# Layer 0 of a two-layer block: half of its attention values made between the expert tiles, their low parts by TensorE, and the value bias added at the turned contexts

## The diff under test

- The bias of the values is no longer a product of two rows. It is added to the turned contexts, as the bias operand of ScalarE's copy (softmax weights sum to one).
- 16 of the 32 units are made early, the other 16 between expert tiles 1 and 18. Twelve units stood between the row maxima before, four do now.
- The low part of an early unit is made in PSUM: TensorE subtracts the high part (a product with minus the identity), and ScalarE copies the rest out. Late units get theirs from VectorE. GpSimd makes none.
- The product of the expert bias takes 128 rows (64 of them zeros) in place of 64.
- The bias of the residual is put into PSUM ahead of the product that it belongs to, where GpSimd had added it to the input. The low parts of the token records go from GpSimd to VectorE, in four blocks.
- GpSimd prepares the expert bias later; buffers of sorted x and of y are shorter (6 for 8 tiles, 4 for 8); the sorted rows come in three loads (8, 24 and 8 tiles) in place of two.

```diff
-V_EARLY = 18
+V_AT_ONCE, V_TOTALS, V_RANKS, V_MAXIMA, V_EARLY = 5, 8, 10, 12, 16
+V_BANKS = [(5 if _u < V_MAXIMA else 0, 6, 7)[_u % 3] if _u < V_EARLY else 7 for _u in range(2 * NT)]
+V_MAXIMA_AT = (2, 8, 14, 20)
+V_TILES = (1, 2, 3, 4, 5, 6, 7, 9, 10, 11, 12, 13, 15, 16, 17, 18)
...
-        PAIRS, LOADS, OWNERS, RING, YS, LATE, HB = TILES // 2, (0, 8, TILES), 8, 4, 8, 2, 3
+        PAIRS, LOADS, OWNERS, RING, XS, YS, LATE, HB = TILES // 2, (0, 8, 32, TILES), 8, 4, 3, 4, 2, 3
...
@@ TensorE
-                    out = bank(V_BANKS[u % 2])
-                    ge(pe, v_high, min(u - 1, V_EARLY))
-                    ge(pe, v_late, u - 1 - V_EARLY)
+                    out = bank(V_BANKS[u])
+                    if V_BANKS[u] in V_BANKS[:u]:
+                        pe.wait_ge(v_low, u - V_BANKS[:u][::-1].index(V_BANKS[u]))
...
                     pe.matmul(out, x_high, blk(wv_part[1], half), start=False, stop=False)
-                    pe.matmul(out, x_low, blk(wv_part[0], half), start=False, stop=False)
-                    pe.matmul(out, all_ones[:, :], blk(v_bias, half), start=False, stop=True).then_inc(v_mm, 1)
+                    pe.matmul(out, x_low, blk(wv_part[0], half), start=False, stop=True).then_inc(v_mm, 1)
+                    if 0 < u < V_EARLY:
+                        rest_of_values(u - 1)
+
+            def rest_of_values(u):
+                if u == 0:
+                    pe.wait_ge(minus_set, 2)
+                pe.wait_ge(v_high, u + 1)
+                pe.matmul(by_head(bank(V_BANKS[u])), minus16[:, :], value(u, 0), start=False, stop=True,
+                          skip_group_check=True).then_inc(v_rest, 1)
...
             for i in range(2 * EARLY):
                 half_of_maximum(i)
-                if V_EARLY + 2 + i < VALUE_UNITS:
-                    units_of_values(V_EARLY + 2 + i, V_EARLY + 3 + i)
-            pe.wait_ge(added, BASE_ADDED + NB)
+                if i in V_MAXIMA_AT:
+                    u = V_MAXIMA + V_MAXIMA_AT.index(i)
+                    units_of_values(u, u + 1)
...
-                pe.matmul(h_bank(j), b1[0:64, w], owner_of_row[0:64, :], start=True, stop=False, skip_group_check=True)
+                pe.matmul(h_bank(j), b1_rows[:, w], owner_rows[:, :], start=True, stop=False, skip_group_check=True)
...
                 if j in SECOND_HEAD_AT:
+                    pe.wait_ge(v_low, V_EARLY + sum(t < j for t in V_TILES))
                     projection(1, SECOND_HEAD_AT[j])
+                if j in V_TILES:
+                    ge(pe, proj_done, NB + sum(t < j for t in SECOND_HEAD_AT))
+                    units_of_values(V_EARLY + V_TILES.index(j), V_EARLY + V_TILES.index(j) + 1)
@@ ScalarE
-                    act.activation(ctxT[:, :], job_bank(j), ACT.Copy).then_inc(job_done, 1)
+                    act.activation(ctxT[:, :], job_bank(j), ACT.Identity, bias=K.col(C_BV + i)).then_inc(job_done, 1)
...
-                    if u < V_EARLY:
-                        ge(act, v_low, u - V_RING + 1)
-                        act.activation(blk(v32, u % V_RING), src, ACT.Copy)
-                    act.activation(value(u, 0), by_head(src), ACT.Copy).then_inc(v_high, 1)
+                    act.activation(value(u, 0), by_head(bank(V_BANKS[u])), ACT.Copy).then_inc(v_high, 1)
+                    if 0 < u < V_EARLY:
+                        rest_of_values(u - 1)
+
+            def rest_of_values(u):
+                act.wait_ge(v_rest, u + 1)
+                act.activation(value(u, HD + 1), by_head(bank(V_BANKS[u])), ACT.Copy).then_inc(v_low, 1)
@@ GpSimd
-            for b in range(NB):
-                pool.wait_ge(xn_turned, TPB * (b + 1))
-                pool.tensor_tensor(tokens(x0, b), tokens(yT, b), spread(bias_row, TPB), ALU.add).then_inc(x0_ready, 1)
...
-            units_of_values(0, 4)
             expert_weights(2)
-            units_of_values(4, 10)
-            pool.wait_ge(x_split, 1)
-            pool.tensor_tensor(record_low[0], tokens(x1), record_high[0], ALU.subtract).then_inc(x_split, 1)
             expert_weights(3)
-            units_of_values(10, V_EARLY)
             pool.wait_ge(empty_step, EMPTY_SET + 16)
             pool.wait_ge(x_second, 16)
             pool.wait_ge(sorter.sem, Sorter.SLOTS)
...
@@ VectorE
+            for b in range(NB):
+                dve.wait_ge(x_split, b + 1)
+                dve.tensor_tensor(record_low[0][:, b * TPB:(b + 1) * TPB, :], tokens(x1, b),
+                                  record_high[0][:, b * TPB:(b + 1) * TPB, :], ALU.subtract).then_inc(x_low, 1)
...
+            dve.memset(b1_rows[64:P, :], 0.0).then_inc(added, 1)
+            dve.memset(owner_rows[64:P, :], 0.0).then_inc(added, 1)
             for i in range(2 * EARLY):
                 half_of_maximum(i)
-                if V_EARLY + 2 + i < VALUE_UNITS:
-                    units_of_values(V_EARLY + 2 + i, V_EARLY + 3 + i)
...
+                if j in V_TILES:
+                    low_part_of_values(V_EARLY + V_TILES.index(j))
```

More of the change, by code:

```diff
@@ L39 @@
 BIG = 1e30
-C_BO, C_VB, C_Q1B, C_K1B = range(4)
-NCOL = 4
+C_BO, C_VB, C_Q1B, C_K1B, C_BV = range(5)
+NCOL = 4 + H // 2
 ROWS = {}
@@ L92, in ge, with spread @@
         eng.wait_ge(sem, value)
[L95 to L97 removed]
+def spread(ap, n, p=P):
+    return ap.rearrange("p (o w) -> p o w", o=1).broadcast_to([p, n, ap.shape[1]])
 def each(ap, w):
@@ L226, with blk2 @@
     CHOSEN = LOGITS + 3 + 4 + 2
+def blk2(t, i):
+    return t.bitcast(F16)[:, i * D:(i + 1) * D]
 def blk(t, b):
@@ L432 @@
 LATE_WEIGHTS_AT = {7: 6, 11: 7}
-TAILS_AT = 4
+TAILS_AT = {4: 1, 28: 2}
+THIRD_WEIGHTS_AT = 12
 PROJ_AT = {5 + 16 * n: n for n in range(NB)}
@@ L551, in first_block @@
         ctxt, ctxT = sb("contexts", NT * P), sb("contextsT", BLK)
-        all_ones = sb("all_ones", P, F16, 2)
+        all_ones, minus16 = sb("all_ones", P, F16, 2), sb("minus_ident", P, F16)
         kq32 = lambda f, n: ctxT[:, :] if f == 1 else blk(kq32_both, n % 2)
         O = ps[:, O_BANK:O_BANK + 2, 0:TPB * OW].rearrange("p b (j w) -> p b j w", w=OW)
[L557 to L562, removed]
+        wv = ctxt[:, 0:H * HD]
+        wv_part = [prob_low[:, PBUF * BLK - (2 - i) * H * HD:PBUF * BLK - (1 - i) * H * HD] for i in range(2)]
+        sorter_space = Space(prob_space[:, 2 * E0 * P:2 * PBUF * BLK])
         empty = all_values[:, 0:2 * TILES * RW].bitcast(F32)
@@ L591, in first_block @@
         sorter = Sorter(ctx, nc, "f0", places, sorter_space, in_wo)
-        xn_ready, xn_turned, xnT_ready, x0_ready = (sem(n) for n in ("xn_ready", "xn_turned", "xnT_ready", "x0_ready"))
-        HIGH, LOW = NB, NB
+        xn_ready, xn_turned, xnT_ready, low_ready = (sem(n) for n in ("xn_ready", "xn_turned", "xnT_ready", "xn_low_ready"))
+        HIGH = NB
         x_loaded = [sem(f"x_loaded{i}") for i in range(2)]
@@ L610, in first_block @@
         x2_step = sem("f0_x2_step")
-        TAILS = 4
+        TAILS = 2 * (len(LOADS) - 1)
+        tails_of = lambda j: 2 * sum(j >= a for a in LOADS[:-1])
         summed, both_added = lambda b: TAILS + 2 * b + 1, lambda b: TAILS + 2 * b + 2
         Y_STARTED = both_added(NB - 1) + 1
-        v_loaded, v_part, v_bias_split, v_bias_moved = (
-            sem(f"v_{n}") for n in ("loaded", "part", "bias_split", "bias_moved"))
-        v_mm, v_high, v_low, v_late = (sem(n) for n in ("v_mm", "v_high", "v_low", "v_late"))
+        v_loaded, v_part, x_low = sem("v_loaded"), sem("v_part"), sem("f0_x_low")
+        v_mm, v_high, v_rest, v_low = (sem(n) for n in ("v_mm", "v_high", "v_rest", "v_low"))
+        minus_set = sem("minus_set")
         ones_set, ones_moved = sem("ones_set"), sem("ones_moved")
@@ L746, in _, with load_rows @@
             load(2)
+            sp.wait_ge(b1_step, B1_SET)
+            sp.wait_ge(added, BASE_ADDED + NB)
+            move(b1_rows[0:64, :], b1, b1_loaded)
+            move(owner_rows[0:64, :], owner_of_row, b1_loaded)
             sp.wait_ge(scattered, 2 * NT * 16)
[L748 to L752, removed]
+            def load_rows(n):
+                a, b = LOADS[n:n + 2]
                 sp.dma_start(rows[:, a * RW:b * RW].rearrange("p (j w) -> p j w", w=RW),
                              K.sorted0[a * P:b * P, :].rearrange("(j p) w -> p j w", p=P)).then_inc(rows_loaded[n], 16)
+            load_rows(0)
+            load_rows(1)
             send_row(0, 0)
@@ L757, in _ @@
             move(k_low[1][HD:HD + 1, :], k_low[0][HD:HD + 1, :], ones_moved)
-            for n in range(NB):
-                moves(1, n)
+            moves(1, 0)
+            moves(1, 1)
+            sp.wait_ge(v_mm, VALUE_UNITS)
+            load_rows(2)
+            moves(1, 2)
+            moves(1, 3)
             sp.wait_ge(y_mm, TILES)
@@ L903, in half_of_maximum @@
                     pe.wait_ge(k_doubled, NB * 16)
+                    pe.wait_ge(added, BASE_ADDED + NB)
+                    pe.wait_ge(v_low, V_MAXIMA - 2)
                 if i == 1:
@@ L931, in _ @@
             pe.wait_ge(K.ident_ready, 2)
```

(94 more changed lines are left out.)

85 lines of the change are left out of this document (37 added, 48 removed).

## The computation

```python
xn = _layernorm(x)
s = _L0_attn_ref(xn, ...)            # layer 0, attention
g = _silu(_L0_ffn_ref(xn, ...))      # layer 0, experts
x = x + s * g
...
def _L0_attn_ref(x, adaptive_scale, Wq, bq, Wk, bk, Wv, bv, Wo, bo, gamma, beta):
    V = (x @ Wv.T + bv).reshape(B, N, H, HD)
    ...
    w = jax.nn.softmax(scores, axis=-1)
    attn = jnp.einsum('bhnm,bmhd->bnhd', w, V).reshape(B, N, H * HD)
    y = x + (attn @ Wo.T + bo)
    ...
def _L0_ffn_ref(src, ...):
    ...
    x = _ln(src + attn_out, ln1_g, ln1_b)
    tok = x.reshape(-1, d)
    probs = jax.nn.softmax(tok @ gate_w.T + gate_b, axis=-1)
    topv, topi = jax.lax.top_k(probs, K)
    ...
    for e in range(E):
        h = jax.nn.relu(tok @ w1[e].T + b1[e]) @ w2[e].T + b2[e]
        moe_out = moe_out + combine[:, e:e + 1] * h
    return _ln(x + moe_out, ln2_g, ln2_b)
```

## Where the time went without the edit

| what | value |
|---|---|
| median of 3 executions | 1626.11 us (1621.93 to 1630.44) |
| the profiled execution | 1625.41 us, span 1623.7 us |
| busy: TensorE, VectorE, ScalarE, GpSimd | 90%, 65%, 56%, 81% of the span |
| granted TensorE clock, 100 to 120 us and 140 to 160 us | 0.55 and 0.50 |
| granted TensorE clock, each 20 us from 160 to 240 us | 1.00 |
| TensorE busy in each 20 us from 160 to 240 us | 20.00, 19.97, 19.99, 19.94 |
| load of the first 8 sorted tiles, 520 KB, issue to landing | 5.1 us |
| load of the other 32, 2080 KB, issue to landing | 11.8 us |
| GpSimd low part of one unit of values | 1.13 us |

### Its profile

The page is one execution under the profiler, slowest core; times in us unless marked ns, Lnnn a source line. Parts: engine busy times, 40 slices in busy tenths (PEclk is TensorE's granted clock), DMA queues, the critical chain, the costliest instruction groups (busy, mean ns, idle before and its releaser), DMA issues. The chain is left out here.

```text
span 1623.7 us, 45931 instructions
## 1 busy us (share of the span) xinstructions
PE 1455.6 (90%) x18473; PEld 852.6 (53%) x18473; DVE 1061.2 (65%) x1274; ACT 913.9 (56%) x1563; POOL 1307.1 (81%) x1285
## 2 busy tenths in 40 slices
PE   4796998999999999998999999999999999299792
PEld 2232774555555555555555555555555555154582
DVE  8868446766676676667667767766666620786454
ACT  3531544656566666665666666666666665266551
POOL 6763447999899999899899999999999998267064
PEclk9656999999999999999999999999999999599996
DMA  4323111100100100010011001001000000232212
GB/s 159 98 66 86 48 48 53 46 18 20 28 20 18 30 20 19 21 27 20 18 25 25 19 20 28 20 20 28 18 18 19 4 2 2 97 94 74 68 44 100
DMA packets 61905, 64.36 MB, mean 40 GB/s; under 512 B 11889, under 2 KB 54265, under 8 KB 61442
## 3 DMA queue, kind: packets, MB, share of 16 engines
q1 hardware_dynamic: 57090, 51.92, 12.1%
q0 software_dynamic: 4608, 9.51, 1.7%
HBM read 22.37 MB, written 15.88 MB: 24 GB/s over the span
## 5 line engine op out<-in xcount | busy, mean ns | idle before, releaser
L1275 POOL TENSOR_TENSOR prob_space<-prob_space 128x512 f16<-128x512 f32 x1024 | 1058.0, 1062 | 68.7 <-ACT prob_space L1179 51.6
L1179 ACT ACTIVATE prob_space<-ps 128x512 f32<-128x512 f32 x1024 | 605.0, 598 | 421.6 <-PE ps L877 420.3
L1318 DVE TENSOR_REDUCE top<-ps 128x1 f16<-128x2048 f32 x242 | 554.5, 2291 | 188.3 <-PE ps L923 188.0
L816 PEld LDWEIGHTS ps<-values,prob_space 128*128 128x128 bf16 x4096 | 384.7, 98 | 215.5 <-issue 70.1
L816 PE MATMUL ps<-values,prob_space 128*128 128x65 f16 x4096 | 487.3, 194 | 2.3 <-POOL prob_space L1275 1.6
L818 PE MATMUL ps<-values,prob_space 128*128 128x64 f16 x4096 | 484.6, 195 | 0.0
L819 PE MATMUL ps<-values,prob_space 128*128 128x65 f16 x4096 | 481.9, 193 | 0.0
L818 PEld LDWEIGHTS ps<-values,prob_space 128*128 128x128 bf16 x4096 | 386.1, 98 | 91.8 <-issue 12.1
L876 PE MATMUL ps<-set 128*128 128x512 f16 x1024 | 389.7, 381 | 4.6 <-DVE yT L1295 3.0
L877 PE MATMUL ps<-set 65*128 65x512 f16 x1024 | 392.1, 383 | 0.0
L819 PEld LDWEIGHTS ps<-values,prob_space 128*128 128x128 f16 x4096 | 385.3, 99 | 0.0
(11 more groups left out here) (390 smaller groups left out, 2012.4 us busy)
## 6 DMA issues: line engine op xcount, KB each, us to landing
set<-set SPq DMA_DIRECT2D x320, 64.0 KB, 2.0
contexts<-in_f_w SPq DMA_DIRECT2D x8, 512.0 KB, 3.9
yT<-in_f_w SPq DMA_DIRECT2D x12, 288.0 KB, 2.8
sorted<-values SPq DMA_DIRECT2D x1, 2600.0 KB, 9.8
sorted<-d_empty SPq DMA_DIRECT2D x1, 2600.0 KB, 9.1
prob_space<-sorted SPq DMA_DIRECT2D x1, 2080.0 KB, 11.8
f_rows<-sorted SPq DMA_DIRECT2D x1, 2080.0 KB, 12.2
yT<-chosen SPq DMA_DIRECT2D x8, 256.0 KB, 3.3
```

Source lines behind the costliest of these rows:

```text
L816: pe.matmul(o, buf(prob_high, j), v[:, 0:OW], start=(mt == 0 and j == 0), stop=False, skip_group_check=True)
L1179: act.activation(blk(prob, u % PBUF), unit_bank(u), ACT.Exp).then_inc(exp_done, 1)
L1275: pool.tensor_tensor(blk(prob_low, u % PBUF), blk(prob, u % PBUF), blk(prob_high, u % PBUF), ALU.subtract).then_inc(low_done, 1)
L1318: dve.reduce_max(top[:, at:at + 1], ps[:, M_BANK:M_BANK + NB, :].rearrange("p b w -> p (b w)"), AX_X).then_inc(max_taken, 1)
```

## Measured

Run time went down by 1.5%.

The changed kernel takes 1600.16 us (median of four, 1599.98 to 1602.50) against 1625.66 us before: ratio 0.9845, 95% interval 0.9817 to 0.9872. The profiled executions have spans of 1600.7 and 1623.7 us.

| from one event to the next | before, us | after, us | shorter by |
|---|---|---|---|
| start to the first residual sum (32.41; 21.89) | 32.4 | 21.9 | 10.5 |
| to the router's first operation (68.39; 55.41) | 36.0 | 33.5 | 2.5 |
| to the slots (87.00; 66.92) | 18.6 | 11.5 | 7.1 |
| to the first row maximum (106.94; 78.82) | 19.9 | 11.9 | 8.0 |
| to the end of the maxima (154.19; 115.81) | 47.3 | 37.0 | 10.3 |

What follows compares the result with a forecast made beforehand. Bounds: VectorE's row maxima of head 0 before the expert tiles, then TensorE in the tiles. Terms: -20 + 2 = -18 us, 2 given back for new waits, giving 1610 us, between 1601 and 1620.

Steps and rivals of the forecast that it cites:

- 20 us gained ahead of the expert tiles: Stage before the expert tiles: the row maxima of head 0 on VectorE end some 20 us earlier than at 154.2 us.
- 2 us lost in them: Expert tiles: 10 us more for sixteen units moved in, 8 us back from the 128-row bias product, net 2 us more.
- 2 us kept back for new waits: Whole kernel: 2 us of the summed 18 us gain given back for new waits.
- GpSimd's work beside the router gone, and with the other savings there 8 us off the start of the maxima: Ahead of the maxima: VectorE loses two units and waits, TensorE a two-row product per unit, GpSimd its router-side work; 8 us.
- 12 us off the maxima, as VectorE loses twelve low parts and the waits ahead of them: Within the maxima on VectorE: low parts 7 us, waits for ScalarE about 5 us; 47.3 us becomes about 35 us.
- The sorted rows are there before the maxima end: GpSimd's scatter, started near 82 us, and the load deliver the rows by 131 us, ahead of the maxima at about 134 us.
- 16 units between the tiles cost 10 us: Expert tiles on TensorE: sixteen units move in at 3 x 0.21 = 0.65 us each, 10 us more.
- The prediction's slow case: About 1639 us if bank 7 makes TensorE wait every tile, the 128-row product saves nothing, the front gains 7 us; slower: 0.04.
- The 128-row bias product saves 0.2 us in each of 40 tiles, 8 us: Expert tiles on TensorE: 128 rows remove the longer gaps around the 64-row bias product, 0.2 us a tile, 8 us back.
- The heads stay as they are: Heads, after the expert tiles: no change in time, ScalarE's added bias being off the path.

## Looking back

### Why the prediction was wrong, and what it had right

The forecast was 1610 us, 1601 to 1620, from 20 us gained ahead of the expert tiles, 2 us lost in them and 2 us kept back for new waits. Measured were 1600.16 us. The direction was right, the size was not.

**The main cause.** Most of the gain lies ahead of the row maxima, which start 28.1 us earlier (78.82 against 106.94 us). The changed kernel has GpSimd do far less beside VectorE (busy for 24.0 us between 12 us and the slots, before for 50.7), and VectorE's operations there are lengthened far less, by some 6 us in all where they had been by some 35. Before, an operation of 0.29 us took 4.17 us beside a GpSimd operation of 4.07 us, and the 16 operations of the first norm 10.68 us, after 4.18. The proof is the run that put 19 GpSimd subtractions of the old kind, some 1.13 us each, into the changed kernel where nobody waited for them: VectorE, without a wait in the second norm, reached the router 12.4 us later, the slots came 15.1 us later of the 20.1 that the change had won there, and the kernel took 8 to 10 us more in the median (three of four executions near 1610 us, one 1601.41 us). Of the 10.5 us won ahead of the first residual sum, moving GpSimd's additions of the bias into PSUM gave 6.0 us in the kernel before, and putting GpSimd's preparation of the expert bias back cost 2.7 us in the changed one. The affected operations are sums and differences with both inputs in SBUF, tensor_scalar operations on SBUF, and some casts (1.29 us for 0.22); reductions and sums with an input in PSUM kept their lengths beside GpSimd (the residual sums 0.69 us in the changed kernel beside GpSimd's low parts of x). The Trainium skill, GPSIMD Engine Reference, section "Key points", says that GpSimd shares its SBUF interfaces with VectorE, with contention for VectorE instructions in a 2-port mode or with two SBUF inputs; by that rule these are the operations to look at, and the trace agrees, with 4.17 us for 0.29.

**It takes both halves.** Relieving VectorE alone gives little in the kernel before. With GpSimd's 18 low parts of values cut to one element a row it went from 1627.98 to 1622.46 us (ratio 0.998, 0.996 to 1.000); with only the bias moved to PSUM from 1629.07 to 1620.37 us (ratio 0.9949). In both, VectorE was through with the norm earlier and then waited 16.9 and 11.5 us, since the router started no sooner, at 71.8 and 68.8 us against 68.4. It waited for the turned blocks of x, and those for a weight chunk in ScalarE's queue (until 55.6 and 49.8 us, before until 55.2) and for two units of values between each pair on TensorE and ScalarE. Part of what was won seems to have gone to TensorE's clock: from 56 to 71 us it was granted 0.61 and 0.50 in these two runs and 0.73 in the kernel before, and the blocks took 13.1 and 14.8 us from the first to the last copy in place of 10.3. In the changed kernel the weight chunk is there at 46.5 us, one unit stands between each pair, and the router starts at 55.4 us. How the 28.1 us divide between lengthened operations, units and weight chunk was not measured apart.

**Step by step.**

- **GpSimd's work beside the router gone, and with the other savings there 8 us off the start of the maxima.** 28.1 us were measured, three and a half times as much. GpSimd's work beside the router stood in the list of savings, but not what it did to VectorE: the estimate named two units of VectorE's with their waits, a short product of TensorE's and GpSimd's work, priced them together at 8 us, and nowhere counted on VectorE's operations getting shorter. The rows were at hand in the trace of the kernel before: the same line of VectorE, a 128x128 difference, took 5.45 us at 26.0 us and 0.29 us at 106.7 us. This is the step that failed.
- **12 us off the maxima, as VectorE loses twelve low parts and the waits ahead of them.** 10.3 us measured (47.3 to 37.0 us), close to the forecast. TensorE's part of the units was not what cost: with 20 units between the maxima in place of four, their low parts made by TensorE and ScalarE, the maxima took 36.7 us.
- **The sorted rows are there before the maxima end.** Wrong, for a stage that became shorter than forecast. The first tile's VectorE work waited for the sorted rows at 118.3 us, 2.3 us behind the maxima; that and the first products put 3.3 us back.
- **16 units between the tiles cost 10 us.** 7.7 us measured, 0.48 us a unit in place of 0.65: with the 16 units made early instead, the tiles took 85.9 us, with them 93.6. The sum of three 512-column products was more than a unit cost. The prediction's slow case, 1639 us with waits for the one bank at every tile, needs some 10 us for these waits that it doesn't price (the 7 us of the front and the 10 us of the units give 1629); at 0.48 us a unit there is no sign of such waits.
- **The 128-row bias product saves 0.2 us in each of 40 tiles, 8 us.** In the traces it saves 0.5 to 1.0 us over all tiles, and in the whole kernel nothing that stands clear. With 64 rows put back the tiles took 94.1 us in place of 93.2 to 93.6, and the kernel 1597.84 us. With 128 rows and no values between the tiles they took 85.9 us, the very time of the kernel before with 64 rows. The local reading was right, as the changed kernel shows inside its tiles (start us, us):

```profile
186.92 0.22 PE L1072 MATMUL ps<-f_w,contexts 128*128 x1
186.97 0.38 PE L1054 MATMUL ps<-yT 128*128 128x512 f16 x1
187.19 0.22 PE L1057 MATMUL ps<-yT,f_w 128*128 128x128 f16 x1
```

  The product starts 0.05 us after its neighbour and the next follows after 0.22 us, where 64 rows had taken 0.15 and 0.32. The Trainium skill, TensorEngine Tiling (Array Packing), section "Key Properties", says that a change of tiling mode drains the engine; this pair of gaps agrees, 0.47 us around a 64-row product and 0.27 us around one of 128 rows. But the tile does not end sooner. Tiles 20 to 39, with no values between them in either kernel, take 43.1 us after and 42.5 us before, and the time comes back as gaps between the products with the expert's second matrix, which start 0.11 us apart in places where 0.06 us is usual. TensorE counts as busy all through, and yet something else sets the pace; what, these runs do not settle.
- **The heads stay as they are.** True of the first exponential, which keeps its 3.8 us behind the last tile. The profiled execution lost 4.4 us later, nearly all within three heads in which three stretches of 20 us were granted 0.91 in place of 1.00; the other three executions were about 2.3 us faster than it, and the changed kernel with 64 rows in the bias product showed neither the dips nor the loss.

**The half of the values moved between the tiles is a loss.** It was expected to buy room between the maxima for a small price. The changed kernel with all values early took 1589.86 us, 10.3 us less, of which 7.7 us lie in the tiles. In the changed kernel TensorE was busy for 19.3 of 30 us between the maxima, at a granted clock of 0.56 from 80 to 110 us; with 20 units there it was busy for 27.9 us and was granted 0.97, so the units fitted beside VectorE's reductions. The gain of the change comes from who makes the low parts and from what GpSimd no longer does, not from this move.

### What to carry to other kernels

Before you sum waits, compare the duration of one kind of operation across the trace: a VectorE operation that is several times longer in one place than in another, beside GpSimd operations on SBUF, is a wait that the profile counts as busy, and work on GpSimd "off the path" is then on it. A gap removed between two matmuls counts only if the pitch of the whole tile goes down, so read the pitch over many tiles and find what else sets it. TensorE's work next to a stage that another engine bounds may be free, and what it costs depends on the granted clock, which moved in these runs between 0.50 and 0.97 from one variant to the next: try it there before moving it into a stage in which TensorE is always busy.

### What the runs showed of the hardware

- A VectorE operation with two SBUF inputs lasted until a GpSimd operation on SBUF that had started 0.05 us before it had ended: 4.17 us for 0.29 us, beside 4.07 us.
- Between the maxima TensorE was granted 0.56 with 60 matmuls in 30 us (busy 19.3 us) and 0.97 with 126 (busy 27.9 us), and the maxima took no longer. In the kernel before, 19.22 busy of 20 us went with 0.55.
- Between matmuls of 128 rows the gaps around one of 64 rows were 0.20 us longer in all than around one of 128 rows, and removing this shortened 40 tiles by no more than 1 us.
